# A new order of the plan; heads dealt out alternately to the two rotation blocks of a pair

### Which function is being tuned?

```python
kv_c = x @ W_kv; kv_c = kv_c * rsqrt(mean(kv_c**2) + EPS) * g_kv     # rank 32
q_c = x @ W_q                                                        # rank 64
k_content, v, q_content = heads(kv_c @ W_kdec), heads(kv_c @ W_vdec), heads(q_c @ W_qdec)
k_rope, q_rope = rope(heads(x @ W_krope)), rope(heads(q_c @ W_qrope))
q, k = concat([q_content, q_rope]), concat([k_content, k_rope])      # 40 components
attn = softmax(where(causal, q @ k.T / sqrt(40), -inf))
x = layernorm(x + merge(attn @ v) @ W_o)
scores = sigmoid(x @ router_w.T); sb = scores + correction_bias
# group score: sum of the two best of four experts; best two groups; best four experts in them
w = scores[topk] / (scores[topk].sum() + 1e-20)
routed = sum over experts of w * (silu(x @ gate_w) * (x @ up_w)) @ down_w
x = layernorm(x + shared_expert(x) + routed)
```

### Which lines change?

The step numbers of the plan are changed: `AHEAD` from 19 to 23, and those of the projections, the rotary blocks, their moves, the split of the maxima and the weighting of the values. The routing of a batch is six items instead of three, and the layer norm's statistics are an item of their own. A rotary block of four heads now takes slots 2i and 2i+1 for its two rows of the tile instead of i and i+4, so that one transfer writes two neighbouring slots (4 KB in one piece for each row, where it was twice 2 KB); the rotary weights are put in that order once at the start, by more and smaller copies on ScalarE and VectorE.

```diff
@@ -33,7 +33,7 @@
              ((0, 2, 0), (1, 2, 256)))
 SB = PS * PAIRS
 MAX_BANKS = (0, 1, 6)
-AHEAD = 19
+AHEAD = 23
 LAST = SB * B
 
 
@@ -54,11 +54,13 @@
 READS = 4
 
 
-BLOCK_AT = (-49, (-47, -45), (-38, -36), (-27, -25), (-17, -15))
-MOVE_AT = (-46, -40, -31, -20, -10)
-READ_AT = (-38, -18)
+BLOCK_AT = (-49, (-47, -43), (-38, -35), (-28, -26), (-17, -15))
+MOVE_AT = (-49, -43, -31, -12, -10)
+READ_AT = (-34, -18)
+ROUTE_AT = (71, 72, 73, 74, 76, 79)
+ROUTES = len(ROUTE_AT)
 ROWS_LEAD = 8
-PV_LAG, TURN_LAG = 14, 16
+PV_LAG, TURN_LAG = 13, 16
 
 
 def moved(use):
@@ -81,20 +83,20 @@
         for m in range(SB):
             put(s + m - AHEAD - 0.25, "max", c, m // PS, m % PS)
         put(s - 72, "load_x", c)
-        put(s - 63, "turn_x", c)
+        put(s - 64, "turn_x", c)
         put(s - 61, "kv", c)
         put(s - 60, "kv_scale", c)
-        put(s - 58, "kv_norm", c)
+        put(s - 59, "kv_norm", c)
         put(s - 57, "kv_high", c)
-        put(s - 56, "kv_low", c)
-        put(s - 54, "kv_turn", c)
+        put(s - 55, "kv_low", c)
+        put(s - 51, "kv_turn", c)
         put(s - 53, "latents", c)
-        put(s - 34, "values", c)
+        put(s - 30, "values", c)
         for n, at in enumerate(BLOCK_AT):
             if n == CONTENTS:
                 put(s + at, "contents", c, n)
                 put(s + at + 1, "high", c, n)
-                put(s + at + 2, "low", c, n)
+                put(s + at + 1, "low", c, n)
             else:
                 for i in range(2):
                     put(s + at[i], "rope", c, n, i)
@@ -105,18 +107,19 @@
         for j in range(SH):
             put(s + READ_AT[j], "read", c, j)
         for g in range(GROUPS):
-            put(s + 2 * PS * (g + 1) - 1 - AHEAD, "split_maxima", c, g)
+            put(s + 2 * PS * (g + 1) + 0 - AHEAD, "split_maxima", c, g)
             put(s + 2 * PS * g - ROWS_LEAD, "rows", c, g)
             put(s + 2 * PS * g - ROWS_LEAD + 1, "place", c, g)
             put(s + 2 * PS * g + PV_LAG, "pv", c, g)
             put(s + 2 * PS * g + TURN_LAG, "turn", c, g)
-        put(s + 30, "load_residual", c)
+        put(s + 33, "load_residual", c)
         put(s + 48, "turn_heads", c)
         put(s + 50, "project_out", c)
-        put(s + 53, "x1", c)
-        put(s + 68, "turn_x1", c)
-        put(s + 70, "logits", c)
-        for n, at in enumerate((72, 73, 76)):
+        put(s + 51, "norm", c)
+        put(s + 54, "x1", c)
+        put(s + 67, "turn_x1", c)
+        put(s + 69, "logits", c)
+        for n, at in enumerate(ROUTE_AT):
             put(s + at, "route", c, n)
     for m in range(LAST):
         put(m + 0.5, "exp", m // SB, m % SB // PS, m % PS)
@@ -229,9 +232,10 @@
         wqq = sb("wqq", [P, 2 * QR])
         wkv = sb("wkv", [P, KR])
 
-        wkr = sb("wkr", [P, 2, NH, 2, RH])
-        wqr_hi = sb("wqr_hi", [P, 2, NH, 2, RH], f32r)
-        wqr_lo = sb("wqr_lo", [P, 2, NH, 2, RH], f32r)
+
+        wkr = sb("wkr", [P, 2, BLOCKS, BH, 2, RH])
+        wqr_hi = sb("wqr_hi", [P, 2, BLOCKS, BH, 2, RH], f32r)
+        wqr_lo = sb("wqr_lo", [P, 2, BLOCKS, BH, 2, RH], f32r)
         wqd_hi = sb("wqd_hi", [P, HD, NH], f32r)
         wqd_lo = sb("wqd_lo", [P, HD, NH], f32r)
         wkd = sb("wkd", [3 * KR, HD, NH], f32r)
@@ -472,7 +476,7 @@
                             for n, which in enumerate(PARTS[side]):
                                 for i in range(BH):
                                     if which == part:
-                                        sp.dma_start((ks if side == "k" else qs)[n * RD:n * RD + RD, t * HPS + i:t * HPS + HPS:BH, :].bitcast(f32),
+                                        sp.dma_start((ks if side == "k" else qs)[n * RD:n * RD + RD, t * HPS + 2 * i:t * HPS + 2 * i + 2, :].bitcast(f32),
                                                      tile[i * RD:i * RD + RD, use % 2, :, :].bitcast(f32)).then_inc(s_mv[use % 2], 16)
                     elif kind == "read":
                         contents = NB * c + CONTENTS
@@ -496,15 +500,15 @@
                         n, made, _ = USE[("turn_x1", c, 0, 0)]
                         after(sp, s_read[n], made)
                         sp.dma_start(x1t_dram[c], x1t[:, :]).then_inc(s_keptt, 16)
-                    elif kind == "route" and u == 2:
+                    elif kind == "route" and u == ROUTES - 1:
                         after(sp, s_cw, c + 1)
                         sp.dma_start(cw_dram[c], cw[:, :, :].rearrange("p n e -> p (n e)")).then_inc(s_keptw, 16)
 
...
@@ -644,9 +648,12 @@
                 act.wait_ge(s_tables, n + 1)
                 act.activation(table[:, n, :], psum[:, n, :], ACT.Copy).then_inc(s_trig, 1)
             act.wait_ge(s_w, 16 * LOADS)
-            act.activation(wqr_hi[:, 0, :, :, :], wqr_raw, ACT.Copy).then_inc(s_prepared[0], 1)
-            for d in range(2):
-                act.activation(wqr_hi[:, 1, :, d, :], wqr_raw[:, :, 1 - d, :], ACT.Copy).then_inc(s_prepared[0], 1)
+            for b in range(SH):
+                act.activation(wqr_hi[:, 0, 2 * b:2 * b + 2, :, :, :].rearrange("p k h d f -> p k h (d f)"),
+                               wqr_raw[:, b, :, :, :, :].rearrange("p k h d f -> p k h (d f)"), ACT.Copy).then_inc(s_prepared[0], 1)
+                for d in range(2):
+                    act.activation(wqr_hi[:, 1, 2 * b:2 * b + 2, :, d, :], wqr_raw[:, b, :, :, 1 - d, :],
+                                   ACT.Copy).then_inc(s_prepared[0], 1)
             act.activation(wqd_hi[:, :, :], wqd_raw.rearrange("c (h e) -> c e h", h=NH), ACT.Copy).then_inc(s_prepared[0], 1)
             act.wait_ge(s_prepared[1], 1)
             act.activation(wkd[0:3 * KR, :, :], wkv_raw[:, 0:P].rearrange("c (h e) -> c e h", h=NH),
@@ -793,16 +800,23 @@
             dve.wait_ge(s_w, 16 * LOADS)
             dve.tensor_scalar(wkv_raw, wkv_raw, gkv[:, 0:1], None, ALU.mult).then_inc(s_prepared[1], 1)
             for d in range(2):
-                dve.tensor_copy(wkr[:, 1, :, d, :], wkr[:, 0, :, 1 - d, :]).then_inc(s_prepared[1], 1)
-            dve.wait_ge(s_prepared[0], 4)
-            dve.tensor_tensor(wqr_lo[0:QR, 0, :, :, :], wqr_raw[0:QR, :, :, :], wqr_hi[0:QR, 0, :, :, :].bitcast(f32),
-                              ALU.subtract).then_inc(s_prepared[1], 1)
-            for d in range(2):
-                dve.tensor_tensor(wqr_lo[0:QR, 1, :, d, :], wqr_raw[0:QR, :, 1 - d, :], wqr_hi[0:QR, 1, :, d, :].bitcast(f32),
+                for b in range(SH):
+                    dve.tensor_copy(wkr[:, 1, 2 * b:2 * b + 2, :, d, :], wkr_raw[:, b, :, :, 1 - d, :]).then_inc(s_prepared[1], 1)
...
@@ -888,6 +902,8 @@
                         after(dve, s_made[n], made)
                         dve.tensor_tensor(z[:, :, :], bank.rearrange("p (n d) -> p n d", n=NT), xr[:, :, :],
                                           ALU.add).then_inc(s_read[n], 1)
+                    elif kind == "norm":
+                        n, made, _ = USE[("project_out", c, 0, 0)]
                         after(dve, s_read[n], made)
                         for t in range(NT):
                             a = dve.bn_stats(st6[:, t, :], z[:, t, :])
@@ -911,6 +927,7 @@
                         link(dve.reciprocal(sc[:, :, :], sc[:, :, :]), s_route, ROUTE_LINKS, c)
                         link(dve.tensor_tensor(sbias[:, :, :], sc[:, :, :],
                                                bias_sb[:, :].unsqueeze(1).to_broadcast([P, NT, E]), ALU.add), s_route, ROUTE_LINKS, c)
+                    elif kind == "route" and u == 1:
                         four = sbias[:, :, :].rearrange("p n (g e) -> p (n g) e", g=NG)
                         a0, a1, a2, a3 = (four[:, :, i:i + 1] for i in range(EG))
                         s0, s1, s2, s3, s4, s5 = (t2[:, i, :].unsqueeze(2) for i in range(6))
@@ -923,8 +940,7 @@
                         link(dve.tensor_tensor(s1, s0, s2, ALU.max), s_route, ROUTE_LINKS, c)
                         link(dve.tensor_tensor(s3, s4, s5, ALU.max), s_route, ROUTE_LINKS, c)
                         link(dve.tensor_tensor(s0, s1, s3, ALU.add), s_route, ROUTE_LINKS, c)
-                    elif kind == "route" and u == 1:
-
+                    elif kind == "route" and u == 2:
                         gs = t2[:, 0, :].rearrange("p (n g) -> p n g", n=NT)
                         NG2 = [P, NT, NG, NG]
                         gt, eq = (v[:, :, :].rearrange("p n (g f) -> p n g f", g=NG) for v in (above, equal))
@@ -939,17 +955,18 @@
                                                sbias[:, :, :].rearrange("p n (g e) -> p n g e", g=NG),
                                                gmask[:, :, :].unsqueeze(3).to_broadcast([P, NT, NG, EG]),
                                                ALU.add), s_route, ROUTE_LINKS, c)
-                    elif kind == "route":
-
+                    elif kind == "route" and u == 3:
                         for t in range(NT):
                             a = dve.max(top8[:, t, :], masked[:, t, 0:E])
```

(37 more changed lines are left out.)

### What did one profiled run look like?

How to read it: one execution, slowest core, us unless ns; L and a number is a source line. 1 busy time by engine, 2 the same in 40 slices (tenths; PEclk the granted TensorE clock), 3 DMA queues, 4 the chain that set the end, 5 groups by cost and what they waited for, 6 DMA issues and landing times.

```text
span 1547.4 us, 23013 instructions
## 1 busy us (share of the span) xinstructions
PE 1235.1 (80%) x7608; PEld 849.9 (55%) x7608; DVE 1084.6 (70%) x2642; ACT 707.7 (46%) x1246; POOL 709.7 (46%) x882
## 2 busy tenths in 40 slices
PE   3478878787878787878787878787878875999997
PEld 1245555554555455545455545454545543788885
DVE  4277777776777677767776767776777755677776
ACT  1125444444445444534454544444444462555553
POOL 3335534443434344434453434353434332676665
PEclk9699999998999899989998989998999897999999
DMA  2888987777787778777777687877786611121221
GB/s 59 138 158 127 164 160 111 151 111 151 111 151 111 151 111 151 111 151 111 151 114 148 111 151 111 151 115 147 112 150 117 113 51 46 37 64 50 57 65 41
DMA packets 129861, 177.76 MB, mean 115 GB/s; under 512 B 23408, under 2 KB 65744, under 8 KB 128208
## 3 DMA queue, kind: packets, MB, share of 16 engines
q1 hardware_dynamic: 128720, 175.25, 63.1%
q10 hardware_dynamic: 1024, 1.05, 0.3%
HBM read 44.63 MB, written 29.88 MB: 48 GB/s over the span
## 4 chain that ended last, share of the span: by engine, by line
PE 56%; DVE 24%; POOL 6%; issue 5%; ACT 5%; DMA 2%; SPq 1%; POOLq 0%; DVEq 0%; ACTq 0%
PE psum L1151 10%; PE psum L1091 9%; PE psum L1134 5%; PE psum L1112 5%; DVE nm L867 5%; PE psum L1095 4%; PE psum L1187 3%; PE psum L1189 3%; PE psum L1188 3%; DVE turned L848 3%; POOL probs L596 2%; PE psum L1116 2%; DVE nmx L873 2%; DVE cw L957 2%; ACT high L698 2%
## 5 line engine op out<-in xcount | busy, mean ns | idle before, releaser
L704 ACT ACTIVATE probs<-psum 128x512 f32<-128x512 f32 x640 | 371.9, 594 | 338.7 <-PE psum L1134 331.6
L867 DVE TENSOR_REDUCE nm<-psum 128x1 f32<-128x512 f32 (+2 forms) x768 | 352.1, 504 | 23.8 <-PE psum L1116 22.6
L1134 PE MATMUL psum<-qs,ks 122*128 122x512 f32 (+3 forms) x1024 | 339.8, 395 | 21.6 <-ACT probs L704 21.5
L580 POOL TENSOR_TENSOR turned<-turned 128x512 f32<-128x512 f32 x128 | 163.5, 1278 | 416.2 <-DVE turned L848 416.2
L1112 PE MATMUL psum<-ks,qs 120*128 120x512 f32 (+3 forms) x1024 | 285.5, 342 | 69.3 <-DVE nm L867 60.0
L848 DVE TENSOR_TENSOR turned<-psum,table 128x1024 f32<-128x1024 f32 x128 | 156.8, 1225 | 177.0 <-PE psum L1091 101.7
L1112 PEld LDWEIGHTS psum<-ks,qs 120*128 120x128 f32 x1024 | 176.6, 202 | 88.2 <-DVE nm L867 63.6
L1134 PEld LDWEIGHTS psum<-qs,ks 122*128 122x128 f32 x1024 | 182.2, 203 | 76.9 <-issue 45.7
L1091 PE MATMUL psum<-xt,wkr 128*128 128x512 f32 x256 | 149.2, 713 | 90.8 <-DVE low L852 86.5
L585 POOL TENSOR_TENSOR low<-turned,high 128x1024 fp32r<-128x1024 f32 x64 | 151.3, 2364 | 120.7 <-ACT high L698 120.7
L1116 PE MATMUL psum<-maskb,identb 128*128 128x256 bf16 (+1 forms) x640 | 175.5, 274 | 0.0
(11 more groups left out here) (169 smaller groups left out, 1986.4 us busy)
## 6 DMA issues: line engine op xcount, KB each, us to landing
ks<-high SPq DMA_DIRECT2D x256, 128.0 KB, 2.4
qs<-high SPq DMA_DIRECT2D x256, 128.0 KB, 7.7
ks<-low SPq DMA_DIRECT2D x128, 128.0 KB, 2.6
qs<-low SPq DMA_DIRECT2D x128, 128.0 KB, 7.9
content_rows<-high SPq DMA_DIRECT2D x16, 512.0 KB, 6.8
content_rows<-low SPq DMA_DIRECT2D x16, 512.0 KB, 8.0
qs<-content_rows SPq DMA_DIRECT2D x32, 256.0 KB
ks<-content_rows SPq DMA_DIRECT2D x32, 256.0 KB
```

Of the source, the lines that this page charges most:

```text
L580: pool.tensor_tensor(out=turned[:, k, 0, :], in0=turned[:, k, 0, :], in1=turned[:, k, 1, :], op=ALU.add).then_inc(s_rot, 1)
L704: act.activation(probs[:, (u // 2) % 2, PS * (u % 2) + k, :], psum[:, 4 + m % 2, :], ACT.Exp, scale=SCALE).then_inc(s_exp, 1)
L867: a = dve.tensor_reduce(nm[:, g % 2, qt, h:h + 1], psum[:, MAX_BANKS[(SB * c + m) % 3], c0:c0 + (qt + 1) * P], AX.X, ALU.max, negate=True)
L1134: a = pe.matmul(psum[:, 4 + m % 2, c0:c0 + w], ks[0:STACK_ROWS + 2, s, kt * P:kt * P + P], qs[0:STACK_ROWS + 2, s, kt * P:T], start=True, ...
```

### How fast was the old version?

| what | value |
|---|---|
| time, median of 3 runs | 1552.14 us (1552.09 to 1558.64) |
| the profiled execution | 1549.15 us |
| its span in the trace | 1547.4 us |
| PE (TensorE matmul) busy | 1235.1 us, 80% |
| DVE (VectorE) busy | 1084.6 us, 70% |
| ACT (ScalarE) busy | 707.7 us, 46% |
| POOL (GpSimd) busy | 709.7 us, 46% |
| the main DMA queue | 128720 packets, 175.25 MB, 63.1% of 16 engines |
| chain that ended last, by engine | PE 56%, DVE 24%, POOL 6%, issue 5%, ACT 5%, DMA 2% |

### What was expected?

No engine was taken as full; TensorE's in-order stream stopping for VectorE set the 77 us period. Waits falling from 13.4 to about 4 us, 2 us from the clock, 4 us returning: 7 us over 13 periods, 1461 us, range 1410 to 1525.

### Did it help?

Change in run time: -3.0%.

The kernel with the change takes 1506.76 us in the median (1503.9 to 1507.78), the kernel before 1552.12 us (1549.67 to 1558.64): a ratio of 0.9696, 95% interval 0.9678 to 0.9713. The profiled execution of after has a span of 1504.8 us, 42.6 us under the 1547.4 us of before.

A forecast was written before the change was run, and what follows sets the result against it.

The forecast's parts named there:

- the likeliest case: Whole kernel: 7 us saved in each of the 13 periods from 214 to 1215 us, 91 us, giving 1461 us.
- The mechanism: Steady part: TensorE's in-order stream stops for VectorE's bursts, 13.4 us a period; breaking up and moving the bursts shortens these waits.
- The waits for VectorE: TensorE's waits for the contents' low part, row maxima and split maxima: to fall from 13.4 to about 4 us a period.
- the routing is what holds up the contents: Steps 31 to 33 of 40: an older batch's routing, in three large pieces, meets the contents; their wait was 48.6 us over eight periods.
- The waits that come back elsewhere: Steady period: some 4 us to return as other waits, since VectorE still has 56 us of work a period.
- a mean DMA share of 0.77: Steady part's DMA: wider transfers lower this share and should keep it from binding at 70 us a period.
- the most that could be had: Steady period of 77 us: 412 matmuls at clock 1.00 would take 65.1 us, saving 11.9 us at the most.
- The strongest way to slower: First maxima of each half: 5 us wait for query transfers, 32 halves cost 160 us, time 1621 us; slower 0.07.
- The clock: TensorE's granted clock in the steady part, 0.91 before: a faster clock was to give back 2 us a period.
- The ends: Time outside the 13 periods from 214 to 1215 us: the prediction put no saving or loss there.

### Why was the prediction right, and where its sum was off?

The forecast was 1461 us within 1410 to 1525, faster with a chance of 0.87. The kernel took 1506.76 us: faster, inside the range, with half of the gain that the likeliest case had. The mechanism was the forecast one. That the time fell inside the range owes something to luck: one term of the sum came out better than put down, two came out worse, and a loss at the start was not in it.

The main cause of the measured outcome is that VectorE's bursts no longer stand in front of what TensorE waits for. With three of them broken up alone (the routing in six pieces, the layer norm's statistics behind the split of the maxima in high and low halves, the subtraction that makes the contents' low half one step earlier) the kernel took 1492.82 us, 61 us under before: all of the change's gain and 14 us more. The statistics alone gave 24 us, the subtraction alone 24 us, the routing alone 11 us. The alternative, that the gain is the wider transfers, is out: with these alone the time was 1554.26 us, a ratio of 0.9988 to 1.001.

The waits for VectorE. They were to fall from 13.4 to about 4 us a period. This step held and was too careful: the waits for contents and maxima fell from 83.5 to 10.8 us over eight periods, 1.4 us a period, and the split's left the list. That the routing is what holds up the contents, as the prediction had it, is not borne out: with the routing in six pieces alone TensorE still waited 6.3 us a period for them, for 6.1 before, while the subtraction's step alone took 6.1 to 3.8. The routing's pieces cut the wait for the maxima from 4.4 to 0.9 us a period and lengthened that for the split from 3.0 to 4.9; they shortened the period by 1.2 us, each of the two others by 1.6.

The waits that come back elsewhere. They were put at 4 us a period. This is the term that was mis-sized: TensorE now waits 58.3 us in eight periods for the queries' last transfers and 13.3 us for the next batch's input, 9 us a period. The prediction argued that wider transfers lower a mean DMA share of 0.77 and keep DMA from binding; alone they took the main queue's share from 63.1% to 62.2%. A mean share says nothing of one transfer's place in the queue: the queries were issued right behind 1 MB of reads (768 KB of the contents from DRAM and 256 KB of the next input), and the last of them landed 13.3 us after its issue. With the contents' reads moved ahead of the keys' transfers, one number, the kernel took 1406.45 us, that wait fell from 107.6 us over the span to 11.6, and the period was 66.4 us, 10.4 under before, for the 11.9 that the prediction gave as the most that could be had. The strongest way to slower, 5 us for each half of a batch because the maxima come 8 steps after the queries' subtraction instead of 13, was thus a real mechanism at less than its price: it struck with 7.2 us once a batch, in the half in which the reads stand between keys and queries. With the lead of the maxima set back from 23 to 19 steps this wait fell to 10.9 us over the span, but TensorE waited 123 us for the split and for the rows of maxima that are moved behind it, and the time was 1511.36 us.

The clock. It was to give back 2 us a period and gave nothing: the granted clock was 0.91 in a steady stretch before and 0.89 after. Behind a wait of 6.1 us for the contents in the kernel before, it was at 0.50 from 607.7 to 609.7 us and back at 1.00 from 610.7; behind one of 4.4 us for the maxima, at 0.50 from 625.0 to 627.0 us and back at 1.00 from 628.0. Behind the wait for the queries it was at 0.50 for 9 us, in which 36 matmuls were done, where stretches of the same length at 1.00 hold 54 to 71. One longer slow stretch took the place of several short ones. When the reads' order took the wait away, the clock of the same stretch was 0.96.

The ends. The prediction counted only the 13 steady periods, 7 us each. They gave 4.5 us each, 58.8 us, and 13.4 us were lost ahead of them, a term that was not in the sum: the first batch's layer norm came at 197.2 us for 183.8. Up to it TensorE waited 26.2 us for the input, the keys and the last rows of the queries, for 11.2 before. With the reads first these waits were 0.6 us and it came at 176.8 us, so what the start lost is the reads' order too.

The pieces of 4 KB are worth 10.5 us in the new plan (1517.21 us without them), where the queries' transfers are waited for, and nothing in the old one, where they were not.

### What carries over to other kernels?

In a kernel whose engines walk one interleaved plan, look for what stands ahead of the awaited instruction in its own engine's stream: 1.6 us of layer norm statistics (641.49 to 643.05 us in the kernel before), put behind the awaited split instead of ahead of it, gave 24 us. After such a gain ask what is now awaited and what lies ahead of that, in the DMA queue as in an engine: a mean DMA share tells nothing of a transfer issued right behind 1 MB of others. And test a large reordering in its parts: here a few of its numbers did better than all of them (1492.82 us for 1506.76), and one more number on top of all took off another 100 us, where the whole change had taken off 45. The few numbers and the earlier reads were not run together.

### What was not expected of the hardware?

A small VectorE instruction beside a long one of GpSimd took as long as that one. The last multiplication of the routing (128x64, L957) in the kernel before, in the timeline:

```profile
620.34 2.34 POOL L585 TENSOR_TENSOR low<-turned,high 128x1024 fp32r<-128x1024 f32 x1 [1.23 <-ACT high L698]
620.70 2.06 DVE L957 TENSOR_TENSOR cw<-sbias,wsum 128x64 f32<-128x64 f32 x1 [0.25 <-DVE wsum L955]
```

It ends at 622.76 us, 0.08 us after GpSimd's subtraction. In the view of this tile its median was 2274 ns before; after, at another place in the order (count: duration ns min/median/max, first and last start):

```profile
L974 DVE TENSOR_TENSOR cw<-sbias,wsum x16: 224/330/345, 250.7 to 1278.6; 128x64 f32<-128x64 f32 x16
```

The Trainium skill ("SBUF — State Buffer", section "SBUF: two separate sides") says that the port pair which VectorE and GpSimd share is locked for a whole instruction, also when VectorE's instruction has two inputs in SBUF, as here, and that the other engine waits. Both traces agree: 2.27 us beside the subtraction, 0.33 us in the median of after (at 683.69 us it stands beside GpSimd's masks of 0.45 us each), and 0.22 us at the least. No run moved this instruction alone, so what it adds to the time by itself stays open.
